# Twelve rows per tap: patch rows ordered plane first instead of tap first

## What was changed

The row of tap j and plane q in `patches` was 12 j + q and becomes 9 q + j. Each tap's transfer therefore writes every ninth partition instead of twelve consecutive ones. The rows of the convolution's weights and of the mask `keep`, which tells which rows belong to the planes 9 to 11, are put in the same order on the host. Sources, sizes and number of the transfers stay.

```diff
-    q3 = np.array([(r % PLANES) >= 9 for r in range(TAPS * PLANES)] + [False, True])
+    q3 = np.array([(r // TAPS) >= 9 for r in range(TAPS * PLANES)] + [False, True])
...
-                sp.dma_start(patches[j * PLANES:(j + 1) * PLANES, par, lo:hi],
+                sp.dma_start(patches[j:TAPS * PLANES:TAPS, par, lo:hi],
                              pad_d[par, :, off + lo:off + hi]).then_inc(patches_in[par], 16)
...
-    w = given["L0_tok_conv_w"].transpose(2, 3, 1, 0).reshape(TAPS, 1, C, S)
+    w = given["L0_tok_conv_w"].transpose(1, 2, 3, 0).reshape(1, C, TAPS, S)
...
-        "conv_w108": np.broadcast_to(w, (TAPS, PLANES // C, C, S)).reshape(TAPS * PLANES, S),
+        "conv_w108": np.broadcast_to(w, (PLANES // C, C, TAPS, S)).reshape(TAPS * PLANES, S),
```

## The computation

```python
logits = lax.conv_general_dilated(img, conv_w, window_strides=(1, 1), padding='SAME', ...)
logits = logits + conv_b[None, :, None, None]
labels = jnp.argmax(logits, axis=1)
masks = (labels[:, None] == seg_ids[None, :, None, None]).astype(img.dtype)
masked = img[:, None] * masks[:, :, None]
score = jnp.einsum('bschw,c->bshw', masked, score_w)
attn = jax.nn.softmax(score.reshape(score.shape[0], S, -1), axis=-1)
...
pooled = jnp.einsum('bschw,bshw->bsc', masked, attn)
feats = pooled @ embed_w + embed_b
...
h = h + attention(layernorm(h))
h = h + experts(layernorm(h))
```

## The kernel as it stood

| | |
|---|---|
| time, median of 3 runs | 7507.04 us (7502.29 to 7545.87) |
| the profiled execution: time, span | 7530.55 us, 7528.8 us |
| PE busy | 6787.7 us (90%) |
| DVE busy | 6095.1 us (81%) |
| ACT busy | 5525.9 us (73%) |
| POOL busy | 2928.3 us (39%) |
| DMA queue q1, share of 16 engines | 59.5%, 558.28 MB |
| mean DMA rate over the span | 76 GB/s |
| tap transfers | 4608 of 97.5 KB |
| chain that ended last, by engine | PE 38%, issue 19%, DVE 13%, ACT 11%, DMA 10%, SPq 5% |

### One profiled run, no edit

How to read it: one execution, slowest core, us unless ns; L and a number is a source line. 1 busy time by engine, 2 the same in 40 slices (tenths; PEclk the granted TensorE clock), 3 DMA queues, 4 the chain that set the end, 5 groups by cost and what they waited for, 6 DMA issues and landing times.

```text
span 7528.8 us, 207258 instructions
## 1 busy us (share of the span) xinstructions
PE 6787.7 (90%) x63018; PEld 5358.6 (71%) x63018; DVE 6095.1 (81%) x15011; ACT 5525.9 (73%) x16385; POOL 2928.3 (39%) x5791
## 2 busy tenths in 40 slices
PE   5899989989899999998999999999999999999998
PEld 4677777777777777777777777777777777777775
DVE  6788878878788888887888888888888888888885
ACT  4777777777777777777777777777777777777773
POOL 3334433434334334343433333343434333333432
PEclk9999999999999999999999999999999999999999
DMA  6665666566656665665666556656666665666561
GB/s 85 79 80 75 77 80 76 75 77 78 77 75 77 80 77 75 80 79 76 78 78 80 76 75 80 78 75 80 78 77 78 75 82 74 78 80 78 74 80 16
DMA packets 394706, 574.00 MB, mean 76 GB/s; under 512 B 260968, under 2 KB 338138, under 8 KB 338139
## 3 DMA queue, kind: packets, MB, share of 16 engines
q1 hardware_dynamic: 393435, 558.28, 59.5%
HBM read 487.62 MB, written 70.40 MB: 74 GB/s over the span
## 4 chain that ended last, share of the span: by engine, by line
PE 38%; issue 19%; DVE 13%; ACT 11%; DMA 10%; SPq 5%; POOL 3%; DVEq 1%; ACTq 0%; POOLq 0%
PE psum L327 10%; ACT onehot L468 10%; PE psum L977 9%; PE psum L328 7%; DMA patches<-planes_pad 7%; DVE negmx L419 7%; PE psum L339 5%; SPq L222 5%; DMA planes_pad<-xs 2%; PE psum L812 2%; ACT expx L794 1%; DVE onehot L423 1%; DMA xin<-in_x 1%; DVE mixb L995 1%; DVE qk L799 1%
## 5 line engine op out<-in xcount | busy, mean ns | idle before, releaser
L468 ACT ACTIVATE onehot<-psum,negmx 128x196 bf16<-128x196 f32 x14592 | 5108.5, 454 | 1453.4 <-DVE negmx L419 1395.7
L419 DVE TENSOR_REDUCE negmx<-psum 128x2 f32<-128x392 f32 (+1 forms) x8320 | 4313.8, 552 | 937.4 <-PE psum L328 903.5
L327 PE MATMUL psum<-wA,patches 128*128 128x196 bf16 x16384 | 3467.6, 266 | 473.8 <-DMA patches<-planes_pad 208.8
L328 PE MATMUL psum<-wB,patches 128*128 128x196 bf16 x16384 | 3280.1, 255 | 12.9 <-issue 12.9
L327 PEld LDWEIGHTS psum<-wA,patches 128*128 128x128 bf16 x16384 | 2509.5, 153 | 991.4 <-ACT onehot L468 436.7
L328 PEld LDWEIGHTS psum<-wB,patches 128*128 128x128 bf16 x16384 | 2581.6, 158 | 186.7 <-issue 183.9
L977 PE MATMUL psum<-wff,xT 128*98 128x384 f32 x4096 | 1534.4, 496 | 93.7 <-issue 52.1
L1002 POOL TENSOR_TENSOR outb<-mixa,mixb 98x192 f32<-98x192 f32 x256 | 201.9, 789 | 2472.3 <-DVE mixb L995 2466.2
L977 PEld LDWEIGHTS psum<-wff,xT 128*98 128x98 f32 x4096 | 597.7, 166 | 466.0 <-issue 385.0
L339 PE MATMUL psum<-onehot,fs 128*32 128x196 bf16 x16384 | 813.4, 304 | 11.5 <-issue 9.4
L339 PEld LDWEIGHTS psum<-onehot,fs 128*32 128x32 bf16 x16384 | 606.3, 223 | 151.1 <-issue 27.9
(11 more groups left out here) (168 smaller groups left out, 6283.2 us busy)
## 6 DMA issues: line engine op xcount, KB each, us to landing
patches<-planes_pad SPq DMA_DIRECT2D x4608, 97.5 KB
planes_pad<-xs SPq DMA_DIRECT2D x128, 292.5 KB, 5.1
xin<-in_x SPq DMA_DIRECT2D x128, 192.0 KB, 27.3
out<-outb SPq DMA_DIRECT2D x128, 147.0 KB
planes_pad<-xs SPq DMA_DIRECT2D x128, 97.5 KB, 5.4
wff<-in_expert_wT SPq DMA_DIRECT2D x2, 576.0 KB
wqk<-in_Wq SPq DMA_DIRECT2D x1, 192.0 KB
wqk<-in_Wk SPq DMA_DIRECT2D x1, 192.0 KB
```

The lines of the kernel that those rows point to most:

```text
L327: pe.matmul(out, tap_rows[par][:, :, w], wA[:, :], start=True, stop=False, skip_group_check=True)
L328: mm = pe.matmul(out, tap_rows[par][:, :, w], wB[:, :], start=False, stop=True, skip_group_check=True)
L419: dve.tensor_reduce(negmx[:, k % RING, 0:m], src, AX.X, ALU.max, negate=True).then_inc(max_ready, 1)
L468: hot = act.activation(onehot[:, k % RING, t], logits[k % SLOTS][:, t * S:(t + 1) * S], ACT.Exp, bias=negmx[:, k % RING, t:t + 1])
```

## Forecast, written ahead of the run

It took the patches' landing, 40 to 45 us after first issue in a cycle of about 58 us, as the bound. Waits of 208.8 + 32.6 less 40.7 us gave 201 us, yet it wrote 7507 - 207 = 7300 us, range 7110 to 7500.

## Measured

The edit saved 3.7% of the run time.

The changed kernel takes 7236.31 us (median of 4 runs, 7232.56 to 7240.97) beside 7511.26 us for the kernel before (4 runs): a ratio of 0.9626, 95% interval 0.9595 to 0.9657, or 275 us less. The forecast was 7300 us, in a range of 7110 to 7500. The profiled execution after has a span of 7232.3 us.

The account below looks back on a forecast made before the run.

Parts of the forecast that it names:

- What bounds the kernel: the landing, close to the end of each round: Per image cycle of about 58 us, tap transfers land 40 to 45 us after first issue; TensorE waits about every second round.
- The DMA engines are held up rather than short of work: During the tap transfers, the sixteen engines are 77 to 83% busy at under 100 GB/s, so they seem held up.
- The change alters only which partitions are written: In the tap transfers, no bytes, transfer or arithmetic are added; only which twelve partitions one transfer writes changes.
- The sum: 207 us, all of it waits for patches: TensorE's waits go if landing shortens by more than 5 us; 207 us were taken off 7507.
- 201 us: TensorE's waits, 208.8 + 32.6 us, less 40.7 us of the first image, which shrinks only partly.
- 32.6 us of weight loads: Second term of TensorE's waits expected to go, 32.6 us, added to 208.8 us.
- 208.8 us: First term of TensorE's waits expected to go, 208.8 us, before deducting 40.7 us of the first image.
- The clock: Clock 0.74 in the stretch with TensorE's wait and 1.00 later; nothing firm was credited for it.
- the loop's own gap of issue stays: The loop's issue gap was expected to remain, given as the reason to credit nothing firm for the clock; no size.
- as waits for ScalarE and VectorE: Part of the 201 us was expected to return as waits for these two engines; no size given.
- Later landing of strided rows: Tap rows landing a tenth later: 4 us on each of 128 rounds, about 8,020 us; chance of slower 0.08.
- the sources in HBM: If the tap transfers' sources held them up, nothing would change; chance of a time within 1% 0.19.

## Review

### Why the forecast was right, and where its sum was not

The main cause: transfers that follow each other wrote the same twelve neighbouring partitions and held each other up, so that an image's patches landed 40.8 us after their first row started; spread over the partitions they land after 27.6 us, and TensorE no longer waits for them. That is worth 275 us, 7511.26 to 7236.31 us.

*What bounds the kernel: the landing, close to the end of each round.* Right, and shown from one side cleanly, from the other in direction. With the old crowded layout and half of the bytes left out, the patches landed after 20.1 us and the kernel took 7242.18 us. With the new layout and the issue slowed by small stores, rows were as short as in the changed kernel (481 ns beside 468), but the patches landed after 43.9 us and the kernel took 7793.56 us, 3.0% more than before the change, with SyncE's issue by then the larger limit.

*The DMA engines are held up rather than short of work.* Right. With the old layout and only the order of issue changed, so that neighbouring transfers went to other partitions, the kernel took 7254.48 us; with the old order issued at 0.75 us per transfer it took 7497.35 us, with rows still at 1,049 ns (one run). With eight taps on every second partition and the ninth on twelve neighbours the kernel took 7261.43 us in one run; the rows of the eight took under 500 ns, those of the ninth rose to 1,190 ns over its four transfers. So it is where transfers under way together write, not how fast they are issued or that they are strided. The Trainium skill (SBUF — State Buffer, Door 1) gives a write port to eight partitions, with 27.2 GB/s as its limit, so that twelve neighbours from a multiple of four have three ports. By the Trainium skill an estimate for the old layout is 3 x 27.2 = 82 GB/s; the traces agree only roughly, as they lie above it, with 88 GB/s over a landing in the kernel before, 89 GB/s with half of the bytes and 99 GB/s in the 10 us from 3540 us of the kernel before. No run here shows the ports themselves, nor which DMA engine carried which row; that it is ports that fill up stays an inference.

*The change alters only which partitions are written.* Missed, without harm: issuing a strided transfer costs SyncE 700 ns where it was 363. The 36 of an image take 27.4 us, and it is now this issue, not the writing, that sets the landing of 27.6 us. There is room for it: the landing is 13 us earlier than before.

*The sum: 207 us, all of it waits for patches.* Here steps failed, though the direction and the cause held. The terms give 201 us; no row gives the other 6. Of these, the 32.6 us of weight loads waiting for patches were counted twice: six weight loads waited in the very stretches in which the matmuls behind them waited, and these are in the 208.8 us. Measured at the matmuls, 183.5 us of waits for patches went.

The clock was given nothing, "since the loop's own gap of issue stays". The gap did stay, but that was no reason: once per turn of the loop TensorE idles before the same matmul, at 54 of them for 129.9 us before (put down to issue) and 154.0 us after (put down to ScalarE's masks). TensorE's busy time fell by 92.0 us all the same, with the clock at its lower level for 268 us where it had been 521 us. The lower clock goes with late patches: it was 267 us with crowded rows that landed early, and 865 us with spread rows that landed late. Left out as well were issue gaps at three other places of the turn, 74.4 us, which vanished. The return "as waits for ScalarE and VectorE" was named but not sized; net of the gap that only changed its name it was 51.5 us, at the masks alone. So 183.5 + 92.0 + 74.4 - 51.5 = 298 us between the two profiled executions, which differ by 296.5 us, and 275 us between the medians. The total of the forecast was 64 us short.

*The rivals.* Later landing of strided rows did not occur, and the sources in HBM were not what held the transfers up: the same sources fed 122 to 141 GB/s.

Open is what the gap once per turn consists of, and why the 74.4 us of other issue gaps arose. Those at the expert layer's matmul (L977), 52.1 us, lay almost wholly (49.9 us) in time in which crowded rows were still under way; they were absent both with crowded rows that landed early and with spread rows that landed late, so neither alone brings them. With the old layout issued slowly, crowded and late, 26.8 us of issue gaps beside the one per turn remained. That the fetching of TensorE's instructions was delayed would fit, but was not shown.

### What to carry to other kernels

If many transfers to SBUF are under way and the DMA engines are busy at a low rate, look at the duration of one row and at which partitions consecutive transfers write; reordering the issue (7254.48 us) does nearly as much as a new layout (7236.31 us) and leaves the data where they are. Such a gain counts only up to the point at which the landing leaves the path: with landings between 20.1 and 29.3 us the time stayed within 0.4%. When a wait is taken away, add to the sum the low-clock time that goes with it, and subtract what the next engine in line will take back. Before a row of waits that vanished is booked as gain and one that grew as loss, look up the idle time at the same instructions in both traces: here 54 gaps left one row for another and did not get shorter.

### What was not expected of the hardware

- A transfer to twelve strided partitions, every second or every ninth, took SyncE 700 ns to issue, to twelve neighbours 363 ns, with rows of the same size.
- Transfers queued with crowded tap transfers were slower too: the 8,192-byte packets of an instruction queue (q14) took 694 ns in the mean before and 408 ns after, the 512-byte rows, nearly all of the image load, 70 and 28 ns. With taps on every second partition but the last tap, just ahead of the image load, on twelve neighbours, the 512-byte rows took 70 ns as well.
- A 64-byte store to HBM after each strided transfer, which made SyncE take 1.22 us per transfer where it took 0.74 us, turned a kernel that gained 3.7% into one that lost 3.0%, as SyncE's issue became 62% of the chain that ended last.
